# Attention scores as pairs of 64-row matmuls, with the MLP's matmuls between the pairs

## The edit

A score instruction pair now uses 64 rows each: bank S0 takes the four heads of partitions 0 to 63, bank S1 those of 64 to 127, three matmuls each, alternating between the halves. `qx` needs four column blocks in place of eight. One signal follows a pair, so the counts on `pe_sc` halve. A pair waits for both masks of the pair before. Two of the four w1 parts, and the w2 blocks of the first 128 tokens, are placed between pairs and attends, and w2 waits for the gelu parts block by block; the turn of `xm` and the logits move behind most of that.

```diff
-        qx = at("qx", [P, 2, 2, 2, 8, P], 48 * KB, R32)
+        qx = at("qx", [P, 2, 2, 2, G, P], 48 * KB, R32)
...
-                        sp.dma_start(qx[r, :, :, :, h, :].rearrange("p a g u n -> p (a g u) n").bitcast(F32),
+                        sp.dma_start(qx[r, :, :, :, h % G, :].rearrange("p a g u n -> p (a g u) n").bitcast(F32),
...
-                dve.wait_ge(s_["pe_sc"], 8 * k + j + 1)
+                dve.wait_ge(s_["pe_sc"], 4 * k + j // 2 + 1)
...
-            def score(k, j):
-
-                u, q = divmod(j, 4)
-                g = q // 2
-                if late(k, 1) or j >= 2:
-                    pe.wait_ge(s_["masks"], 8 * k + j - 1)
-                mm3((S0, S1)[j % 2][:, :], both(kt, g, tok(u)),
-                    [qx[:, a, g, u, 4 * (q % 2):4 * (q % 2) + 4, :].rearrange("p h n -> p (h n)") for a in range(2)]
-                    ).then_inc(s_["pe_sc"], 1)
+            def score(k, i):
+
+                u, g = divmod(i, 2)
+                if late(k, 1) or i:
+                    pe.wait_ge(s_["masks"], 8 * k + 2 * i)
+                for n, (part, a) in enumerate(((kt_h, 0), (kt_l, 0), (kt_h, 1))):
+                    for b, bk in enumerate((S0, S1)):
+                        r = slice(b * 64, (b + 1) * 64)
+                        ins = mm(bk[:, :], part[r, g, tok(u)], qx[r, a, g, u, :, :].rearrange("p h n -> p (h n)"),
+                                 start=(n == 0), stop=(n == 2))
+                ins.then_inc(s_["pe_sc"], 1)
...
+            def w1_part(k, j, f):
...
+            def w2_first(k, blocks):
+                for n in blocks:
+                    pe.wait_ge(s_["htl_done"], 4 * (k - 1) + n // 2 + 1)
+                    w2_part(0, (n,))
...
-                    for j in range(4):
...
+                    for j in range(2 if f else 4):
+                        w1_part(k, j, f)
...
                     score(k, 0)
+                    if m:
+                        w1_part(k, 2, f)
                     score(k, 1)
+                    attend(k, 0, b)
+                    attend(k, 1, b)
+                    if m:
+                        w1_part(k, 3, f)
+                    score(k, 2)
+                    attend(k, 2, b)
+                    attend(k, 3, b)
                     update(k, 1, b)
+                    score(k, 3)
+                    attend(k, 4, b)
+                    attend(k, 5, b)
...
-                if f:
-                    attend(k, 0, b)
-                    for j in range(2, 8):
-                        score(k, j)
-                        attend(k, j - 1, b)
-                        if j == 6 and b:
-                            x3_turn()
-                        if j == 7 and b:
-                            logits()
-                    otr(k, 0, m)
-                    attend(k, 7, b)
                 if m:
                     if f:
                         pe.wait_ge(s_["o_done"], 2 * k + 1)
-                    pe.wait_ge(s_["htl_done"], 4 * k)
...
-                    w2_part(0, range(8))
+                    w2_first(k, range(4))
+                if f:
+                    if b:
+                        x3_turn()
+                    if m:
+                        w2_first(k, range(4, 6))
+                    attend(k, 6, b)
+                    if b:
+                        logits()
+                    attend(k, 7, b)
+                    otr(k, 0, m)
+                    if m:
+                        w2_first(k, range(6, 8))
+                elif m:
+                    w2_first(k, range(4, 8))
```

More of the change, by code:

```diff
@@ L317, in step @@
                     if late(k, 1):
-                        sp.wait_ge(s_["pe_sc"], 8 * k)
+                        sp.wait_ge(s_["pe_sc"], 4 * k)
                     for h in range(8):
                         r = slice(h * DH, (h + 1) * DH)
-                        sp.dma_start(qx[r, :, :, :, h, :].rearrange("p a g u n -> p (a g u) n").bitcast(F32),
+                        sp.dma_start(qx[r, :, :, :, h % G, :].rearrange("p a g u n -> p (a g u) n").bitcast(F32),
                                      q_hl[r, :, :, :].rearrange("p a g (u n) -> p (a g u) n", u=2).bitcast(F32)).then_inc(s_["expanded"], 16)
@@ L364, in _ @@
             step(NS + 1, NS // 2, 1, False, False, True, False)
-            sp.wait_ge(s_["pe_sc"], 8 * NS)
+            sp.wait_ge(s_["pe_sc"], 4 * NS)
             sp.dma_start(sd_raw[:, :, :], shd.rearrange("(c p) n -> p c n", p=P)).then_inc(s_["sh_w"], 16)
@@ L655, in step @@
                     if late(k, 1):
-                        act.wait_ge(s_["pe_sc"], 8 * k)
+                        act.wait_ge(s_["pe_sc"], 4 * k)
                     nc.scalar.activation(kt_h[:, :, :], two(R2), ACT.Copy).then_inc(s_["kt_done"], 1)
@@ L1406, in _ @@
             TAIL = 6
+            def w1_part(k, j, f):
+                if j == 0 and f:
+                    pe.wait_ge(s_["vx_done"], k + 1)
+                if j == 2 and f:
+                    pe.wait_ge(s_["kl_done"], k + 1)
+                if j == 3:
+                    pe.wait_ge(s_["gelu"], 4 * (k - 1) + 1)
+                for a in range(2):
+                    n = 2 * j + a
+                    for c in range(KC):
+                        ins = mm3(two((R0, R1, R2, R0)[j])[:, a, :], both(w1_p, c, tok(n)), both(y2, c, every),
+                                  c == 0, c == KC - 1)
+                ins.then_inc(s_["pe_w1"], 1)
+            def w2_first(k, blocks):
+                for n in blocks:
+                    pe.wait_ge(s_["htl_done"], 4 * (k - 1) + n // 2 + 1)
+                    w2_part(0, (n,))
             def w2_part(u, blocks):
```

## The computation

```python
def attn_layer(x):                     # x: [4, 1024, 256]
    y = layer_norm(x) * s1 + c1
    q, k, v = y @ wq, y @ wk, y @ wv   # 16 heads x 16
    phi_q, phi_k = relu(q) + 1e-3, relu(k) + 1e-3
    kv  = cumsum(phi_k (x) v)          # causal, along the sequence
    num = phi_q . kv
    den = phi_q . cumsum(phi_k)
    x = x + (num / den) @ wo
    y = layer_norm(x) * s2 + c2
    return x + gelu(y @ w1 + b1) @ w2 + b2

h = x + layernorm(attn_layer(layernorm(x)))
out = h + layernorm(mixture(layernorm(h)))
```

## Baseline

| | before |
|---|---|
| time, median of 3 runs | 1073.82 us |
| span of the profiled execution | 1074.8 us, granted clock 0.970 |
| its own busy times | PE 952.5 us (89%), DVE 637.3 (59%), ACT 322.0 (30%), POOL 292.2 (27%) |
| chain that ended last | PE 57%, DVE 14%, issue 12%, DMA 6% |
| 95 to 685 us (most of the attention stage) | PE busy 531.63 us, DVE 408.60 us of 590 |
| `qx` transfers | x128, 64.0 KB each, 2.4 us from issue to landing |
| a w1 or w2 matmul (256 columns), start to start | 0.12 us |
| a score and an attend in turn (223.89 to 225.36 us) | 1.47 us, 0.80 of it the score |

### Its profile

The page is one execution under the profiler, slowest core; times in us unless marked ns, Lnnn a source line. Parts: engine busy times, 40 slices in busy tenths (PEclk is TensorE's granted clock), DMA queues, the critical chain, the costliest instruction groups (busy, mean ns, idle before and its releaser), DMA issues.

```text
span 1074.8 us, 20383 instructions
## 1 busy us (share of the span) xinstructions
PE 952.5 (89%) x6654; PEld 779.1 (72%) x6655; DVE 637.3 (59%) x1566; ACT 322.0 (30%) x665; POOL 292.2 (27%) x372
## 2 busy tenths in 40 slices
PE   3789998999999999999999976897999999998992
PEld 2578777778877877787787765897566666666991
DVE  5567776777767676776767546654222323223995
ACT  2234134224323323332332333333222222222330
POOL 4021331332223133323313230433111111111454
PEclk9899999999999999999999987999999999999996
DMA  5461231121212112121211214798111111112664
GB/s 158 92 168 30 80 70 30 43 67 30 67 40 67 31 45 63 29 68 39 68 20 49 50 49 157 249 321 292 37 47 49 39 49 47 41 44 75 203 203 137
DMA packets 91056, 92.57 MB, mean 86 GB/s; under 512 B 9633, under 2 KB 79650, under 8 KB 91010
## 3 DMA queue, kind: packets, MB, share of 16 engines
q1 hardware_dynamic: 87602, 82.64, 28.0%
q0 software_dynamic: 3408, 9.33, 2.4%
HBM read 50.23 MB, written 33.33 MB: 78 GB/s over the span
## 4 chain that ended last, share of the span: by engine, by line
PE 57%; DVE 14%; issue 12%; DMA 6%; POOL 4%; ACT 4%; SPq 1%; DVEq 0%; POOLq 0%; ACTq 0%
PE bank L1615 13%; PE bank L1326 9%; PE bank L1327 7%; PE bank L1328 7%; PE bank L1632 6%; PE bank L1371 4%; DMA xn<-scratch_xn 3%; PE bank L1389 3%; DVE xm L816 3%; PE bank L1368 2%; PE bank L1623 2%; DVE z L816 1%; ACT y2t_x L648 1%; PE bank L1397 1%; POOL rs_a L509 1%
## 5 line engine op out<-in xcount | busy, mean ns | idle before, releaser
L1615 PE MATMUL bank<-ew,qt 128*128 x312 | 141.5, 596 | 0.4 <-issue 0.3
L911 DVE TENSOR_TENSOR st<-bank,cs 128x512 f32<-128x512 f32 x128 | 88.1, 689 | 70.8 <-PE bank L1328 70.0
L1615 PEld LDWEIGHTS bank<-ew,qt 128*128 128x128 f32 x312 | 56.7, 192 | 57.5 <-issue 57.5
L564 POOL DMA_INDIRECT scratch_yr<-ot,idx_r x39 | 37.8, 968 | 201.6 <-ACT ot L762 201.6
L1326 PE MATMUL bank<-sx_hi,sgu_hi 128*128 128x256 f32 x256 | 75.0, 293 | 13.2 <-DVE sx_lo L1070 8.3
L522 POOL TENSOR_TENSOR ht_lo<-ht_x,ht_hi 128x512 fp32r<-128x512 f32 x64 | 81.3, 1300 | 0.0
L1326 PE MATMUL bank<-y2t_hi,w_hi 128*128 128x256 f32 x256 | 75.8, 296 | 3.5 <-DVE y2t_lo L952 3.3
L1326 PE MATMUL bank<-w_hi,ht_hi 128*128 128x256 f32 x256 | 78.3, 306 | 0.0
L1632 PEld LDWEIGHTS bank<-ew,st 128*128 128x128 f32 x312 | 59.2, 190 | 25.3 <-issue 19.3
L1632 PE MATMUL bank<-ew,st 128*128 x312 | 73.8, 379 | 0.9 <-DVE st L1210 0.9
L1327 PE MATMUL bank<-y2t_hi,w_lo 128*128 128x256 f32 x256 | 73.8, 288 | 0.0
(11 more groups left out here) (210 smaller groups left out, 2502.7 us busy)
## 6 DMA issues: line engine op xcount, KB each, us to landing
qx<-q_hl SPq DMA_DIRECT2D x128, 64.0 KB, 2.4
scratch_xs<-hh SPq DMA_DIRECT2D x3, 1670.5 KB, 10.5
xs_t<-scratch_xs SPq DMA_DIRECT2D x39, 128.5 KB, 2.1
xin<-in_L_attn_inputs SPq DMA_DIRECT2D x16, 256.0 KB, 2.8
xr<-in_L_attn_inputs SPq DMA_DIRECT2D x16, 256.0 KB, 3.3
scratch_h<-hh SPq DMA_DIRECT2D x16, 256.0 KB, 2.2
scratch_xn<-xm SPq DMA_DIRECT2D x16, 256.0 KB, 2.7
scratch_xt<-x3t SPq DMA_DIRECT2D x16, 256.0 KB, 3.4
```

The costliest lines, as they stand in the source:

```text
L564: nc.gpsimd.indirect_dma_start(out=yr_d, out_offset=bass.IndirectOffsetOnAxis(ap=idx_r[par][:, 0:1], axis=0), in_=y_r[par], in_offset=None ...
L911: nc.vector.tensor_tensor(st[j % 4][:, :, :], (S0, S1)[j % 2][:, :].rearrange("p (h n) -> p h n", h=G), causal.rearrange("p (a n) -> p a n ...
L1615: ins = mm(bank[2 * par + a][:, :], xst[par][:, c, :], w[:, c, :], start=(c == 0), stop=(c == KC - 1))
```

## Timing with the edit

The kernel needs nearly the same time, 0.41% more.

The changed kernel took 1079.92 us (median of six runs, 1078.12 to 1081.60) against 1074.63 us for the kernel before in the same comparison. The ratio is 1.0041, 95% interval 1.0025 to 1.0058: a little slower. The span of the profiled execution was 1077.4 us, granted clock 0.963.

The account below looks back on a forecast made before the run. It took turns between TensorE and VectorE, with the same VectorE chain after the logits, to bound a step: steady steps gain almost nothing, the first two and the one after the last attention some 5 us, giving 1,069 us, range 1,048 to 1,094.

Parts of the forecast that it names:

- this delay of the logits: In a steady step, VectorE's logit copy was to start near 235.9 us, against 235.41 before.
- The halves run at the same time, so a pair costs 0.8 us for two scores: Score matmuls: a pair costs 0.8 us where two scores cost 1.6, removing about 2.8 us per step from TensorE.
- The forecast's way to the slower side: Halves do not overlap, each pair costs 1.5 us, adding some 2.3 us in fourteen steps: 1,105 us; slower 0.38.
- The first pair must wait for the query copies, and the second for two masks: Step start: pair 0, ready about 218.5, waits for copies until about 220; pair 1 waits for masks until 222.75 us.
- From pair 1 to the logits TensorE has 12.9 us of work: Pairs, attends, w1, update, w2, turn and logits sum to 12.9 us, so the logits end at about 235.7 us.
- Behind the logit copy, 0.6 us of VectorE's waits go: From logit copy to `av` turn: about 0.6 us fewer VectorE waits, turn at 240.9 against 240.97 us.
- The first two steps and the step after the last attention give some 5 us: Outside the steady steps: less VectorE work or a wait by blocks may give some 5 us.

## Review

### Why the prediction missed by a little

The forecast was 1,069 us, faster; the kernel took 1079.92 us, 0.41% slower than before. **The main cause** is where w2 stands. Six of its blocks were placed ahead of the gate logits, VectorE needs the logits before it can go on to the next input, and it waited 3.24 us in a steady step where it had not waited at all. The forecast saw this delay of the logits but made it 0.5 us; it was 1.19. With the w2 blocks alone put back behind the logits the kernel took 1070.73 us, 0.5% faster than before (ratio 0.9928 to 0.9976), and a steady step fell from 37.72 to 37.04 us (37.43 before the change).

- *The halves run at the same time, so a pair costs 0.8 us for two scores.* Right in kind, 0.89 us measured. It was to take 2.8 us a step from TensorE (3.0 by the forecast's own figures, for eight scores took 6.2 us); it took 2.6. With full-height scores in the same new order the kernel took 1099.27 us: the pairs are worth 1.41 us a step there. The forecast's way to the slower side, halves that do not overlap at 1,105 us, did not happen. The Trainium skill, "TensorEngine Tiling (Array Packing)", section "Theoretical Speedup", gives up to twice the speed where a matmul's small dimension is 64 or less, here the 64 rows of the contraction; the trace agrees in the pace, two half matmuls in 0.24 us for one full one in 0.23.
- *The first pair must wait for the query copies, and the second for two masks, so the early start is lost.* Right: TensorE waited 1.54 us for the copies, and the first mask came right behind VectorE's `x3` normalisation, 1.07 us earlier than before. The second pair started 7.93 us behind the start of `y2t_lo`, the VectorE subtraction that opens w1; the forecast puts it at 8.00 (222.75 less 214.75 us).
- *From pair 1 to the logits TensorE has 12.9 us of work, so VectorE's logit copy comes about 0.5 us later than before.* **This is the term that was mis-sized.** It came 1.19 us later. The terms that the forecast lists add up to 12.8 us, and the stretch took 13.8 us: three pairs were 0.3 us dearer in sum, and six attends that follow a pair or another attend cost 0.77 us each, not the 0.67 us read where a full-height score stood in front, 0.6 us in sum. The other terms nearly cancel.
- *Behind the logit copy, 0.6 us of VectorE's waits go, so a step gains almost nothing (0.07 us).* About 0.8 us went, so the turn of `av` (the transposed attention result, on which the next step hangs) came 0.40 us later; a steady step lost 0.29 us, some 4 us over the thirteen or so steps.
- *The first two steps and the step after the last attention give some 5 us.* Some 3 us came, and mostly from a place that the forecast does not name. The changed kernel is 3.6 us ahead at the second `x2` sum (87.65 us in place of 91.21), and loses 0.5 us from the last such sum to the end. Of these, 3.4 us lie before the first TensorE turn (12.75 us in place of 16.19): `qx` is half as large, GpSimd clears it in 3.51 us in place of 6.92, and the VectorE normalisation beside that clear, for which TensorE waits, took 3.88 us in place of 7.29. The first step became 1.1 us longer from its first TensorE turn to its `x2` sum (37.69 to 38.77, at a granted clock of 0.90 up to that sum, 0.94 before), the second 1.2 us shorter (37.33 to 36.13), so the reason given, less VectorE work or a wait by blocks, brought nothing in sum. This step of the forecast was argued, not read from rows, and it alone turned a level result into a forecast of faster.
- *Not in the forecast:* one step of the profiled execution worked at the lower clock after a wait of 1.89 us for the copies and took 2.2 us more than the same step before. The steady steps with a wait of some 1.5 us at the same place kept the full clock, and with the w2 blocks put back one such step remains in a kernel that is faster than before.

So the mechanism was right (the saved time turns into waits), but the delay of the logits was sized too small, which turned a gain of 0.07 us a step into a loss of 0.29 us. Nor would the pairs have brought much in the old order: with the pairs alone the kernel took 1074.51 us, ratio 0.9962 to 1.0026, as before. TensorE saves some 2.6 us a step there (eight scores of 0.70 to 0.80 us against four pairs of 0.89), and then waits 1.47 and 0.58 us for masks, since a pair fills both score banks and VectorE has to empty both; before, it waited 0.99 us in that stretch. Dearer attends take 0.6 us more, and the 0.41 us by which the logit copy still comes earlier mostly goes while VectorE waits for TensorE behind the logits (0.92 us, 0.61 before). A step keeps 0.16 us.

### What to carry to other kernels

When two engines hand work to each other in turns, a cheaper matmul may only change who waits; follow the other engine's next needed result (here the logits) and place filler work behind what it needs, not ahead of it. Results made in pairs leave no bank free when there are only two to put them in: the next pair waits until both are emptied. Look for gains outside the loop too: here half as large a buffer to clear was worth 3.4 us at the start. And price a piece of work in the neighbourhood that it will have: an attend behind a pair or another attend cost 0.1 us more than one behind a full-height score.

### What the runs showed of the hardware

At the start of the program a VectorE normalisation lasts as long as a GpSimd clear beside it. The clear of `qx` took 6.92 us in the kernel before and 3.51 us in the changed one; the two `z` instructions, which start 0.1 us behind it, took 7.29 and 3.88 us, both ending 0.47 us behind the clear. Both kernels with the full `qx` show 7.29 us, all four with the half-size one 3.88 us. The same form on `x`, with GpSimd idle, took 0.74 us.

The `xm` normalisation has that form too. Its two instructions on 128x256 from buffer to buffer took 2.25 us in the kernel before, 1.79 us in the step of the changed kernel, 2.72 us with full-height scores in the new order, and 2.75 us in the two kernels that have pairs and all of w1 ahead of the scores.

```profile
226.28 1.79 DVE L816 TENSOR_SCALAR xm<-hh,mv_h,rs_h 128x256 f32<-128x256 f32 x2
```

GpSimd is at work at that time as well: in the kernel with the pairs alone its `ht_lo` subtractions run right across it.

```profile
224.68 5.07 POOL L522 TENSOR_TENSOR ht_lo<-ht_x,ht_hi 128x512 fp32r<-128x512 f32 x4
```

The Trainium skill, "SBUF — State Buffer", section "SBUF: two separate sides", says that a GpSimd instruction and a VectorE instruction in a mode with two ports contend for one pair of ports, which the first to start holds for its whole instruction. The traces fit it: the `z` instructions end with the clear, a `ht_lo` takes 1.3 us (four in 5.07), and the two `xm` instructions together lose 1.0 to 2.0 us. That VectorE waits for GpSimd's work is shown for the clear, where half the work took 3.4 us from both; that the ports are the reason is not. At `xm` no run changed GpSimd's work, so there the cause is argued and not shown. If it is the same, the order of the matmuls changed the time of a VectorE instruction through the moment at which GpSimd's work fell.
